# First self attention: the second half of each score row rounded one step after the first, with the first half's maximum as its initial value

## The edit

The second half of step n - 1 is now rounded after the first half of step n. The first pass puts its maximum into `mx`; the second takes `mx` as initial value and leaves the row's maximum in `mb` itself. The joining `tensor_tensor` and its semaphore are gone, and GpSimd waits for the second pass. TensorE makes the scores in the new order: in step n the first half of step n + 3 and the second half of step n + 2. The counts of the semaphore of rounded halves, and of made ones, follow `turn`.

```diff
-            mx = [m2.sb(f"mx{i}", [P, 2], BF16) for i in range(NU)]
+            mx = [m2.sb(f"mx{i}", [P, 1], BF16) for i in range(NU)]
...
+            def turn(n, half):
+                if half == 0:
+                    return 1 if isinstance(n, int) and n == 0 else 2 * n
+                return 2 * NS if isinstance(n, int) and n == NS - 1 else 2 * n + 3
...
                         if n >= 1:
-                            pe_.wait_ge(s_rd, 2 * (n - 1) + half + 1)
+                            pe_.wait_ge(s_rd, turn(n - 1, half))
...
                         for half in range(2):
-                            if n + 3 < NS:
-                                scores(n + 3, half)
+                            if n + 3 - half < NS:
+                                scores(n + 3 - half, half)
                             transposes(n, u, half)
                             if n >= 2:
                                 values(n - 2, (u - 2) % NU, half)
...
-                    for n in range(3):
-                        scores(n, 0)
+                    scores(0, 0)
+                    for n in range(2):
+                        scores(n + 1, 0)
                         scores(n, 1)
...
                     def rounded(n, u, half):
-                        wait(dve, s_tp, 2 * (n - NU) + 2, n - NU)
-                        dve.wait_ge(s_sc, 2 * n + half + 1)
-                        nc.vector.tensor_scalar(rows[u][:, half * 1024:(half + 1) * 1024], pS[half][:, :],
-                                                1.0, None, ALU.mult, ALU.max,
-                                                accum_out=mx[u][:, half:half + 1]).then_inc(s_rd, 1)
-
-                    def maximum(n, u):
-                        dve.wait_ge(s_rd, 2 * n + 2)
-                        nc.vector.tensor_tensor(mb[u][:, :], mx[u][:, 0:1], mx[u][:, 1:2], ALU.max).then_inc(s_mx, 1)
+                        dve.wait_ge(s_sc, turn(n, half))
+                        here = rows[u][:, half * 1024:(half + 1) * 1024]
+                        if half == 0:
+                            wait(dve, s_tp, 2 * (n - NU) + 2, n - NU)
+                            nc.vector.tensor_scalar(here, pS[0][:, :], 1.0, None, ALU.mult, ALU.max,
+                                                    accum_out=mx[u][:, :]).then_inc(s_rd, 1)
+                        else:
+                            dve.wait_ge(s_rd, turn(n, 0))
+                            nc.vector.tensor_scalar(here, pS[1][:, :], 1.0, mx[u][:, :], ALU.mult, ALU.max,
+                                                    accum_out=mb[u][:, :]).then_inc(s_rd, 1)
...
                         rounded(n, u, 0)
-                        if not first:
-                            maximum(n - 1, (u - 1) % NU)
                         if outputs:
                             recip(n - 13, b)
-                        rounded(n, u, 1)
+                        if not first:
+                            rounded(n - 1, (u - 1) % NU, 1)
                         if outputs:
                             quotients(n - 13, b)
...
-                    maximum(NS - 1, NU - 1)
+                    rounded(NS - 1, NU - 1, 1)
...
                     def step(n, u):
-                        pool.wait_ge(s_mx, n + 1)
-
+                        pool.wait_ge(s_rd, turn(n, 1))
                         pool.sem_inc(s_go, 1)
```

More of the change, by code:

```diff
@@ L274, in l0_attention_heads @@
             s_vt = m.sem("a_vtile")
-            s_sc, s_rd, s_mx = m.sem("a_scores"), m.sem("a_rounded"), m.sem("a_max")
+            s_sc, s_rd = m.sem("a_scores"), m.sem("a_rounded")
             s_go, s_df, s_tp, s_ex = m.sem("a_begun"), m.sem("a_diff"), m.sem("a_transposed"), m.sem("a_exp")
```

## What the kernel has to compute

```python
q = qkv[:, 0].reshape(b, h, s, hd).astype(jnp.bfloat16)   # hd = 16; k and v likewise
scores = jnp.einsum('bhqd,bhkd->bhqk', q, k) / scale
attn = jax.nn.softmax(scores, axis=-1)
o = jnp.einsum('bhqk,bhkd->bhqd', attn, v)
```

## Where the time went without the edit

| | |
|---|---|
| time, median of 3 (lowest, highest) | 3368.96 us (3361.8, 3370.19) |
| the profiled execution: time, span | 3361.29 us, 3359.5 us |
| granted TensorE clock, mean over the span | 0.953 |
| TensorE matmul (PE), busy over the span | 3055.7 us (91%) |
| VectorE (DVE) | 2373.0 us (71%) |
| GpSimd (POOL) | 1735.9 us (52%) |
| ScalarE (ACT) | 1697.8 us (51%) |

### Profiler output for the unedited kernel

One profiled execution on the slowest core, in us unless ns is written; L12 is line 12 of the kernel. 1 busy time (PEld: TensorE's weight loads), 2 busy tenths in 40 slices (PEclk: granted clock), 3 DMA queues, 4 the chain that ended last, 5 costly groups with the idle time before them and its releaser, 6 DMA issues. The chain is left out here.

```text
span 3359.5 us, 62575 instructions
## 1 busy us (share of the span) xinstructions
PE 3055.7 (91%) x24201; PEld 1779.1 (53%) x24201; DVE 2373.0 (71%) x4987; ACT 1697.8 (51%) x2102; POOL 1735.9 (52%) x1163
## 2 busy tenths in 40 slices
PE   7999999989999999999999827779989999999797
PEld 3666666654555555555555406646654434444346
DVE  5999999945676666776667382175448979888418
ACT  3888888843444444444444322222325756666641
POOL 5999999924878788787888802223440000000002
PEclk9999999989999999999999958979988999999898
DMA  2000000020000000000000076610021201210101
GB/s 69 9 2 2 2 2 2 27 55 3 4 1 4 1 4 4 1 4 1 4 1 1 1 236 195 168 41 1 1 45 18 28 9 23 28 21 2 34 1 38
DMA packets 65530, 91.51 MB, mean 27 GB/s; under 512 B 9586, under 2 KB 55539, under 8 KB 64371
## 3 DMA queue, kind: packets, MB, share of 16 engines
q1 hardware_dynamic: 61682, 83.17, 9.8%
q0 software_dynamic: 3072, 4.34, 0.7%
q10 hardware_dynamic: 512, 0.26, 0.0%
HBM read 62.34 MB, written 10.65 MB: 22 GB/s over the span
## 5 line engine op out<-in xcount | busy, mean ns | idle before, releaser
L980 DVE TENSOR_REDUCE x0hm<-x0pM 128x1 f32<-128x400 f32 (+1 forms) x1024 | 536.6, 568 | 211.8 <-PE x0pM L884 203.5
L434 POOL TENSOR_SCALAR rows<-rows,mb 128x1024 bf16<-128x1024 bf16 x512 | 568.0, 1121 | 96.5 <-DVE mb L382 96.5
L376 DVE TENSOR_SCALAR_CACHE_REDUCE rows<-pS 128x1024 bf16<-128x1024 f32 x512 | 605.6, 1208 | 2.0 <-PE pS L312 1.5
L445 ACT ACTIVATE prT<-pP 128x1024 bf16<-128x1024 bf16 x512 | 522.3, 1024 | 109.9 <-PE pP L323 92.4
L1445 DVE TENSOR_REDUCE x1hm<-x1pM 128x1 f32<-128x400 f32 (+1 forms) x1024 | 518.9, 566 | 67.5 <-PE x1pM L1331 64.1
L1564 ACT ACTIVATE x1pr<-x1pST 128x1024 f32<-128x1024 f32 (+1 forms) x416 | 403.9, 1022 | 216.1 <-PE x1pST L1383 216.0
L844 POOL TENSOR_TENSOR x0acc<-x0acc,o_nat 128x1024 f32<-128x1024 f32 (+1 forms) x176 | 422.1, 2398 | 84.7 <-ACT o_nat L1091 64.9
L844 POOL TENSOR_TENSOR x0acc<-x0acc,x0pr 128x1024 f32<-128x1024 f32 (+1 forms) x176 | 421.7, 2396 | 83.7 <-ACT x0pr L1091 61.6
L2678 POOL MEMSET f_tri<- 128x128 f32 x1 | 0.2, 209 | 676.2 <-POOLq L1236 676.2
L1331 PE MATMUL x1pM<-x1sk,x1sq 64*128 64x400 f32 (+1 forms) x1024 | 321.9, 443 | 15.0 <-DVE x1ql L1436 4.1
L1091 ACT ACTIVATE x0pr<-x0pST 128x1024 f32<-128x1024 f32 (+1 forms) x208 | 211.9, 1027 | 234.3 <-PE x0pST L928 230.4
(11 more groups left out here) (367 smaller groups left out, 5072.1 us busy)
## 6 DMA issues: line engine op xcount, KB each, us to landing
m_w<-in_moe_w1T SPq DMA_DIRECT2D x16, 1024.0 KB, 11.4
m_w<-in_moe_w2T SPq DMA_DIRECT2D x16, 1024.0 KB, 8.4
acc_d<-m_zero SPq DMA_DIRECT2D x8, 514.0 KB, 8.2
m_acc<-acc_d SPq DMA_DIRECT2D x8, 514.0 KB, 5.6
x1sq<-x1qh SPq DMA_DIRECT2D x32, 128.0 KB, 4.0
x1sk<-x1kh SPq DMA_DIRECT2D x32, 100.1 KB, 3.6
rows_d<-m_xr SPq DMA_DIRECT2D x1, 2176.0 KB, 7.8
g_xN<-in_x SPq DMA_DIRECT2D x1, 2048.0 KB, 8.4
```

The costliest lines, as they stand in the source:

```text
L376: nc.vector.tensor_scalar(rows[u][:, half * 1024:(half + 1) * 1024], pS[half][:, :], 1.0, None, ALU.mult, ALU.max, accum_out=mx[u][:, half ...
L434: nc.gpsimd.tensor_scalar(r, r, -1.0, mb[u][:, 0:1], ALU.mult, ALU.add).then_inc(s_df, 1)
L445: nc.scalar.activation(prT[u][:, half * 8:(half + 1) * 8, :], pP[half][:, :, :], ACT.Exp, scale=-1.0 / HD ** 0.5).then_inc(s_ex, 1)
L980: emptied(nc.vector.tensor_reduce(hm[g % 2][:, a, t, i % 8 // 2:i % 8 // 2 + 1], bank(name)[:, 0:w], AX.X, ALU.max, negate=True), name)
```

## Measured

Run time stayed within half a per cent, down by 0.48%.

The changed kernel takes 3348.28 us (median of 7; 3343.52 to 3354.34), beside 3362.79 us for the kernel before in the same series (median of 7). The ratio is 0.9952, 95% interval 0.9941 to 0.9963: 16.1 us are gained (3362.79 x 0.0048), between 12.4 and 19.8 us.

The account below looks back on a forecast made before the run. VectorE was taken to bound the first self attention: 33.6 us saved by removing the join, less 4 us given back by GpSimd and TensorE, some 30 us, so 3368.96 - 30 = 3339 us, range 3328 to 3362 us.

Parts of the forecast that it names:

- VectorE sets the pace of the stage, as it shows no idle time: First self attention: over 500 us of its steady part VectorE never idles, so it bounds the stage at about 2.42 us a step.
- Removing the join saves 0.14 us in 224 steps and 0.07 us in 32, 33.6 us: VectorE's joining maximum goes: 0.14 us in 224 of 256 steps, 0.07 us where it precedes the reciprocal, 31.4 + 2.2 us.
- The sum took the new second pass at the old 1.14 us: VectorE's two passes over a step's scores were kept at 1.14 us each, giving a new pitch of 2.28 us.
- a risk, of 0.2 us a pass: Initial-value tile makes each of 256 second halves 0.2 us dearer: 51 us against 33.6 us saved, 3386 us; chance of slower 0.1.
- GpSimd, which starts 1.14 us later against VectorE, still fits: GpSimd's 2.22 us of subtractions start later; the loop through TensorE and back takes 5.2 us, against 5.7 us available.
- TensorE's 1.15 us a half step and the value tile give back about 4 us: TensorE's scores-to-scores pitch, no shorter than the new half step, plus one value tile a head; 4 us covers GpSimd too.
- The range of 3328 to 3362 us: Forecast range for the whole kernel's time around 3339 us, expected to hold 8 times in 10.

## Afterwards

### Why it gained, and why only half of what was predicted

The change makes the kernel faster by 16.1 us, ratio 0.9952 (0.9941 to 0.9963), where 30 us (3339 us) had been predicted. The main cause of the gain is the joining instruction that is gone; without it, and with nothing in its place (the first half's maximum left out of the result), the kernel took 3335.3 us, ratio 0.9920. The main cause of the missing half is the new pass: with a one-column tile as its initial value it costs 1.205 us from start to start in place of 1.143 us, and with that initial value alone taken out of the changed kernel its passes fell to 1.214 us of duration from 1.274 us and its time to 3334.6 us, ratio 0.9918.

Point by point:

- *VectorE sets the pace of the stage, as it shows no idle time.* True of the changed kernel: with 0.06 us less in its second pass the time went down by 0.34 points of the ratio, 11 us. Not true of the kernel before in most of its steps: 0.06 us more in either of its passes, by a constant tile as initial value, left the distance from join to join at 2.429 us (median) and the time within 0.1% (ratios 1.0011 and 1.0003). The wait that set its pace lay inside the join, where it counts as busy.
- *Removing the join saves 0.14 us in 224 steps and 0.07 us in 32, 33.6 us.* Right in size: the means of all starts are 0.132 and 0.072 us, 29.6 + 2.3 = 31.9 us. But it was read as time that VectorE itself needs, and 0.055 us of the 0.132 us were not. The join, a `tensor_tensor` with two inputs in SBUF, waited for the end of GpSimd's subtraction of the row before (it ended at 400.99 us, as that did), and GpSimd's next start came 0.21 us after the join. Together they held the step at 2.22 + 0.21 = 2.43 us. With the join made a `tensor_reduce` with one input, and nothing else changed, it held the next pass back by 0.077 us and the kernel took 3348.8 us, ratio 0.9963 (0.9949 to 0.9976). This also explains why 0.06 us more in either pass of the kernel with its join changed next to nothing: VectorE's work grew into the wait.
- *The sum took the new second pass at the old 1.14 us.* This is the step that failed. An initial value was named only as a risk, of 0.2 us a pass; it costs 0.062 us, and 256 x 0.062 = 15.9 us belong in the sum. It costs that with the first half's maximum and with a constant alike.
- *GpSimd, which starts 1.14 us later against VectorE, still fits.* Right: the kernel without join and initial value takes the same with the stagger (ratio 0.9918) as without (0.9920).
- *TensorE's 1.15 us a half step and the value tile give back about 4 us.* The size came out near, at 3.2 us, and by the value tile alone. In the kernel before TensorE's scores came 1.15 and 1.28 us apart in turn; in the changed kernel without the initial value it kept up with 1.145 us in every half step, so its 1.15 us was a pace that VectorE had set, no limit. The value tile does cost: VectorE waits 0.21 us for scores after each of 15 value tiles.
- *The range of 3328 to 3362 us* held the result, since it left room for terms that were not in the sum. That 3348 us lies only 9 us from the 3339 us is in part luck: the sum started from 3368.96 us, the median of three runs, and seven runs gave 3362.79 us. The gain itself was missed by 14 us of 30.

The sum as measured: -31.9 + 15.9 + 3.2 = -12.8 us, against -11.9 us for the stage in the two traces. The measured 16.1 us (12.4 to 19.8) are some 3.3 us more, which no run here assigns, though the interval reaches down to the sum; the later stages, untouched by the change, were shorter by 5.5 us in the one execution that was profiled.

The stagger itself is needed for the initial value: in the old order, with the join gone and the initial value taken from the pass just before, that pass's maximum had to be waited for 0.21 us each step, and the kernel took 3400.8 us, ratio 1.0121.

### What to carry to other kernels

Before a short instruction is priced by the gap it makes, look at what the other engines end at the same instant: a wait with no semaphore behind it shows only as a longer instruction and two equal end times, and never as idle time, and a form with one SBUF input may give back as much as a restructuring. Where a VectorE pass gets a one-column tile in place of nothing as its initial value, put a price on it from the start; here, in passes of 128x1024, it was 0.06 us each. When the bounding engine gets faster, a neighbour whose pitch equals its own may only have been following it: its pace is not its limit until something has run it faster.

### What the runs showed of the hardware

- A VectorE pass of 128x1024 with a maximum as accumulator takes 1.143 us from start to start, and 1.203 to 1.205 us when its initial value is a one-column bfloat16 tile, whether that was written a step ago or once at the start.
- A pass that needs the maximum of the pass just before it starts 0.21 us later than one that doesn't (400.76 to 400.97).
- A `tensor_tensor` of one column with two SBUF inputs lasts 0.15 us, and 0.22 us where it starts 0.22 us ahead of the end of a running subtraction of GpSimd's, whose end it then shares (153 of 204 joins); a `tensor_reduce` of the same two columns lasts 0.15 us beside the same work.
